# Closings and sort stream moved ahead in a tick schedule, rectifyings moved back in ScalarE's queue

## What was changed

`START[o]` is the first tick of attention o's slot; the second layer of image f (f up to 6) is attention 2f + 2.

- The closings of images 0 to 4 go from ticks 3 to 7 of slot 2f + 4 to tick 12 of slot 2f + 3 and the four behind it, 7 ticks earlier; that of image 6 goes from tick 255 to 250; those of images 5 (217) and 7 (271) stay.
- The sorts start 8 ticks behind their closing instead of 10, with image 5's 3 later than that. Their first ticks were 83, 115, 147, 179, 211, 238, 265, 281, with the end at 301; they become 74, 106, 138, 170, 202, 228, 258, 279, with the end at 299.
- On ScalarE the rectifying of a tick's first row is done behind the take-over of the weighted sums, the evacuation of similarities and the late stage part, instead of ahead of them; that of its second row behind the row maxima's transposes, the projections, the differences and the sort's own exponentials, instead of ahead of them.

No arithmetic is added or removed.

```diff
         for f in range(B):
-            s0 = START[2 * f + 4] if f < B - 3 else START[13] if f == B - 3 else START[15] if f == B - 2 else END
-            CLOSE_AT.append(place("close", f, list(range(s0 + 3, s0 + 8)), CLOSE))
+            s0 = START[2 * f + 3] + 12 if f < B - 3 else {B - 3: START[13] + 3, B - 2: START[15] - 2, B - 1: END + 3}[f]
+            CLOSE_AT.append(place("close", f, list(range(s0, s0 + 5)), CLOSE))
...
-        SORT_AT = [CLOSE_AT[f] + 10 for f in range(B)]
-        SORT_AT[B - 3] = (SORT_AT[B - 4] + SORT_AT[B - 2]) // 2
+        SORT_AT = [CLOSE_AT[f] + 8 for f in range(B)]
+        SORT_AT[B - 3] += 3
         SORT_AT.append(SORT_AT[-1] + 20)
...
                 for d in attend_at(tick):
                     exponential(HEADS * d)
                     exponential(HEADS * d + 1)
-                for n in scores_at(tick)[:1]:
-                    if rectified(n // 2):
-                        rectify(n // 2)
                 for q, step in project_at(tick):
                     if step == 0:
                         take_pv(q)
...
                     stage_late(tick - 1, *STAGE[tick - 1])
+                for n in scores_at(tick)[:1]:
+                    if rectified(n // 2):
+                        rectify(n // 2)
                 for d in attend_at(tick):
                     exponential(HEADS * d + 2)
...
                 for d in attend_at(tick):
                     exponential(HEADS * d + 3)
-                for n in scores_at(tick)[2:3]:
-                    if rectified(n // 2):
-                        rectify(n // 2)
                 for q in rows_at(tick):
                     max_rows(q)
...
                 for u, p in PIECE_AT.get(tick, ()):
                     piece(u, p)
+                for n in scores_at(tick)[2:3]:
+                    if rectified(n // 2):
+                        rectify(n // 2)
                 if tick in LAST_AT:
                     last_piece(*LAST_AT[tick])
```

## The program it belongs to

```python
x = x + conv_block(layernorm_c(x))     # 8 images, 128 x 32 x 32
#   t = silu(bn(cv1(x)));  ys = [t[:, :64], t[:, 64:]]
#   for i in range(2):                 # layers
#       z = silu(bn(conv3x3(ys[-1])))
#       q, k, v = split(qkv(z));  a = softmax(q.T @ (k + r) * 16 ** -0.5)
#       ys.append(ys[-1] + silu(bn(m_cv2(v @ a.T))))
#   return silu(bn(cv2(concat(ys))))
t = tokens(x)                          # (8, 1024, 128)
t = t + ffn(layernorm_t(t))
#   sim = einsum(t @ W_q, keys)        # 2 sides, 8 heads, 64 keys
#   sx, sy = top16(sim[0]), top16(sim[1])
#   scores, idx = top16(sx[:, None] + sy[None, :])
#   h = softmax(scores) * gelu(t @ down[idx]);  out = h @ up[idx]
```

## Baseline

| what | value |
|---|---|
| time, median of 3 runs | 2032.18 us (2030.56 to 2033.56) |
| profiled execution: its own time, its span | 2024.92 us, 2023.1 us |
| TensorE matmul (PE) busy | 1576.9 us, 78% |
| VectorE (DVE) busy | 1455.7 us, 72% |
| ScalarE (ACT) busy | 1029.4 us, 51% |
| GpSimd (POOL) busy | 600.4 us, 30% |
| chain that ended last, by engine | PE 49%, DVE 30%, ACT 8%, issue 7% |

### Its profile

One profiled execution on the slowest core, in us unless ns is written; L12 is line 12 of the kernel. 1 busy time (PEld: TensorE's weight loads), 2 busy tenths in 40 slices (PEclk: granted clock), 3 DMA queues, 4 the chain that ended last, 5 costly groups with the idle time before them and its releaser, 6 DMA issues.

```text
span 2023.1 us, 30454 instructions
## 1 busy us (share of the span) xinstructions
PE 1576.9 (78%) x7623; PEld 572.9 (28%) x7746; DVE 1455.7 (72%) x8751; ACT 1029.4 (51%) x1935; POOL 600.4 (30%) x1047
## 2 busy tenths in 40 slices
PE   2768997899998888888988788878787867856332
PEld 1422232233333232322332233223232212222111
DVE  3124745566668786678777877887778968899996
ACT  0001662454655665657676757676766654632211
POOL 5010011110121433224342434243423432344443
PEclk9995997999999998899989998999899987976565
DMA  1020211212204030313031302222020020000000
GB/s 42 21 47 27 43 23 46 49 33 58 48 20 82 21 41 6 55 43 71 1 60 42 70 1 42 50 49 43 27 35 32 12 50 6 27 1 11 1 12 11
DMA packets 42729, 68.73 MB, mean 34 GB/s; under 512 B 11092, under 2 KB 17720, under 8 KB 42552
## 3 DMA queue, kind: packets, MB, share of 16 engines
q1 hardware_dynamic: 42552, 66.77, 15.8%
HBM read 43.28 MB, written 22.94 MB: 33 GB/s over the span
## 4 chain that ended last, share of the span: by engine, by line
PE 49%; DVE 30%; ACT 8%; issue 7%; DMA 3%; SPq 2%; another core or an unknown queue 1%; POOL 0%; ACTq 0%; POOLq 0%; DVEq 0%
PE PS L1191 8%; PE PS L1219 7%; PE PS L1209 7%; PE PS L1272 6%; DVE simr L964 4%; DVE srt L969 4%; DVE candr L984 3%; PE PS L1148 3%; ACT P L800 3%; DVE candr L996 3%; DVE srt L958 3%; DVE rel L1020 2%; DMA part_scratch<-parts 2%; DVE top L978 2%; DVE mx L1023 2%
## 5 line engine op out<-in xcount | busy, mean ns | idle before, releaser
L800 ACT ACTIVATE P<-PS 128x512 f32<-128x512 f32 x1024 | 566.7, 595 | 139.2 <-PE PS L1209 108.8
L1209 PE MATMUL PS<-Qs,Ks 128*128 128x512 bf16 x908 | 358.1, 398 | 89.1 <-ACT P L800 86.3
L1191 PE MATMUL PS<-Ks,Qs 128*128 128x512 bf16 x698 | 281.0, 406 | 84.5 <-DVE mx L1020 41.5
L1023 DVE TENSOR_REDUCE mx<-PS 128x1 f32<-128x512 f32 x384 | 247.0, 684 | 136.1 <-PE PS L1191 112.3
L782 ACT ACTIVATE rel<-PS 128x512 f32<-128x512 f32 x320 | 191.3, 598 | 257.3 <-PE PS L1191 253.1
L1020 DVE CUSTOM_DVE_ANT_0 rel<-rel,PS 128x512 f32<-128x512 f32 x320 | 217.2, 679 | 113.6 <-PE PS L1191 75.5
L1219 PE MATMUL PS<-P,vt 128*32 128x512 f32 x2048 | 285.4, 631 | 0.4
L1209 PEld LDWEIGHTS PS<-Qs,Ks 128*128 128x128 bf16 x1024 | 103.5, 102 | 542.5 <-ACT P L800 414.1
L1148 PE MATMUL PS<-sim_w,TC 128*128 128x512 f32 x256 | 168.9, 748 | 58.7 <-ACT sim L755 53.7
L964 DVE MATCH_REPLACE8 simr<-srt,sim 128x64 f32<-128x64 f32 x1024 | 200.2, 208 | 0.0
L1191 PE MATMUL PS<-Kd,Qs 128*128 128x512 bf16 x319 | 128.2, 402 | 39.3 <-ACT P L800 20.1
(11 more groups left out here) (168 smaller groups left out, 2141.7 us busy)
## 6 DMA issues: line engine op xcount, KB each, us to landing
part_scratch<-parts SPq DMA_DIRECT2D x48, 256.0 KB, 2.2
Qs<-part_scratch SPq DMA_DIRECT2D x96, 128.0 KB
Ks<-part_scratch SPq DMA_DIRECT2D x96, 128.0 KB
xc<-in_x SPq DMA_DIRECT2D x8, 512.0 KB, 4.6
t_scratch<-T SPq DMA_DIRECT2D x8, 512.0 KB, 3.0
T_res<-t_scratch SPq DMA_DIRECT2D x8, 512.0 KB, 5.1
X_res<-in_x SPq DMA_DIRECT2D x8, 512.0 KB, 5.8
out_dram<-late SPq DMA_DIRECT2D x16, 256.0 KB, 2.0
```

Source lines behind the costliest of these rows:

```text
L800: act.activation(P[:, d % 2, n % HEADS, :], PS[:, ST[n % 2], :], ACT.Exp, scale=float(HD) ** -0.5).then_inc(p_ready, 1)
L1023: dve.tensor_reduce(mx[:, q % 2, row, kh:kh + 1], PS[:, MX[kh], :], AX.X, ALU.max).then_inc(mx_done, 1)
L1191: pe.matmul(PS[:, MX[kh], :], Qs[o % 2][:, h, q0:q0 + 128], keys_of, start=True, stop=True).then_inc(mx_ready, 1)
L1209: pe.matmul(PS[:, ST[n % 2], :], Ks[s][:, h, 128 * c:128 * c + 128], half_of(Qs[s][:, h, :], half), start=True, stop=True).then_inc(st_rea ...
```

## Expected

It took TensorE as the fuller engine in the middle and VectorE as full at the end, with the sort setting the end. Sum: 2032.2 - 34.4 + 4.6 = 2002 us, range 1978 to 2024.

## On the chip

Slower: a run takes 0.65% more time than it did.

| | before | after |
|---|---|---|
| time, median | 2031.75 us | 2041.99 us |
| runs | 2016.97 to 2037.38 | 2026.61 to 2056.41 |
| ratio | | 1.0065, 95% interval 1.0035 to 1.0094 |
| span of the profiled execution | 2023.1 us | 2034.1 us |

By this ratio the kernel became slower by 0.65%, about 13 us.

What follows compares the result with a forecast made beforehand.

Steps and rivals of the forecast that it cites:

- the 4.6 forecast: On TensorE, where the moved sort work lands: 2.67 tiles at 1.71 us for a tile's two similarity matmuls add 4.6 us.
- the end is VectorE's: In the last stretch VectorE is full, 79 of 80 us busy, and the sort sets the end.
- 34 us less there: At the end, 2.67 sort tiles done ahead, at 12.9 us each, take 34 us of VectorE work out.
- the largest step: Sort work leaving the end goes to earlier ticks with VectorE about a fifth free, costing only 4.6 us of TensorE.
- The idle fifth: In the middle VectorE is busy 158 of 200 us, so about a fifth of its time is free for sort work.
- moved, not removed: Closings at new ticks: the next stage step on TensorE awaits their results before the similarities do, so nothing is counted.
- the rectifyings' order: ScalarE's queue: other work fills some waiting, VectorE's row maxima get tiles later; plus and minus 0, perhaps a few us gained.
- Its strongest way to slower: Late second rectifying holds VectorE and next scores 0.4 us in some 160 ticks, 64 us: 2066 us; slower given 0.11.

## Looking back

### Why the prediction was wrong

- It forecast 2002 us, 1.5% faster; the kernel took 2041.99 against 2031.75 us, 0.65% slower (0.35 to 0.94%). The main cause: the moved work is paid for where it lands. The 30 us that the earlier sort saves at the end are spent before it, where the trace loses 37 us instead of the 4.6 forecast: 16 us up to the second half of the seventh attention, where the sort runs 2.25 tiles ahead of its old place, and 21 us behind that, where the closings stand at new ticks. These ticks cost 0.96% (0.62 to 1.31%), about 20 us, with nothing else changed. How the 21 us divide among the parts of the change is not settled. The rectifyings' new order, by itself 0.74% faster (0.37 to 1.11%), did not make up for the loss.
- Right: the end is VectorE's, and work moved out of it shortens it. It foresaw 34 us less there; from the last half of the last attention to the first sorted tile of image 7 the trace has 66.7 us instead of 96.6, so 30.
- Wrong, the largest step: that this work goes to ticks where VectorE has a fifth of its time free and costs only TensorE's 4.6 us for the similarities. The idle fifth was read in a stretch at 1300 to 1500 us, but there the amount of sort work per tick does not change; what changes is the stretch from about 540 to 735 us, which gets 2.25 tiles more. With the closings moved and the sorts left at their old ticks the trace lost 4 us up to the second half of the seventh attention, with the sorts ahead as well 27; with the rectifyings moved too it lost 2 and 16. So the sort's work cost some 15 to 23 us there, where 4.6 were counted. In which ticks of the stretch it stood made no difference: with the first nine left as they were and the others fuller, the loss was 27 again. In the full change VectorE became busy for 45.7 of 47 us in the first half of the sixth attention. The 4.6 us were also short as TensorE's own price: the 1.71 us taken for a tile's two matmuls is one of them, which the profile lists as two instructions. All 64 tiles had 168.9 us, 2.6 each, so 7 us.
- Idle time of VectorE there is not free time. With 225 more MAX8 in nine of those ticks and nothing else, 27.9 us of VectorE work in a stretch where it had been busy 57.5 of 90.5 us, everything behind came 13.6 us later, and the kernel took 1.13% longer (0.59 to 1.68%). TensorE, ScalarE and VectorE take turns in each row, so a longer VectorE delays the next score matmul even where the busier engine is TensorE (84 of the 90.5 us): its weight loads waited 8.4 us for row maxima instead of 3.1, while VectorE's own wait for scores fell from 20.0 to 12.2 us. The Trainium skill, in "Perfetto Trace Analysis", section "Identifying the Most-Contended Engine", calls occupancy a fair measure for VectorE of how close the engine is to roofline. By that measure, 64% here, VectorE was not at its limit, and half of the added work was added time all the same.
- Wrong: that the closings are moved, not removed, and so count for nothing. With their new ticks and the old sorts the kernel was 0.96% slower. The 32 ticks of two attentions took 218.9 us in that trace instead of 212.9. In the five ticks that one closing left, VectorE had been busy for 28.6 of 31.8 us; with 9.2 us less of TensorE's work they became 5.6 us shorter. In the five that it entered, 12.0 us more of TensorE's work made them 11.4 us longer, though TensorE had been idle for 7.5 of 28.9 us there. Over four closings 19.8 us were given back and 41.3 us added. The granted clock in the ticks entered was 0.92 instead of 1.00, which by an estimate (0.08 of their 40.3 us) is at most 3 of the 11.4 us. Why TensorE's idle time there took nothing in is not shown. The prediction asked who needs the closing's results; what it left out is the price of the work itself in the ticks that it leaves and in those that it enters.
- Wrong in size: the rectifyings' order was counted as zero. By itself it took 0.7%, about 15 us: ScalarE's wait ahead of the rectifyings fell from 253 to 167 us over the whole span. The first move alone gave 0.9999, so the gain needs the second one. With the closings and sorts moved, the kernel with both moves (1.0065) cannot be told from the one with none (1.0046), and the cause of that is not settled.
- Its strongest way to slower, VectorE held up by late rectifyings, is there as a wait (29 us became 80 between 900 and 1700 us) but was not what made the kernel slower: with the rectifyings undone and the schedule kept, it was still 0.46% slower than before (0.08 to 0.83%).

### What to carry to other kernels

Before moving work ahead into "idle" time, read the stretch that receives it, not one like it, and take an engine's idle time as free only where no other engine waits for that engine in each round: here half of the added VectorE work became added time. Work that moves without changing is not free: price it in the place that it leaves and in the one that it enters. Here four moved closings gave back 20 us in the ticks that they left, which VectorE nearly filled, and added 41 us in those that they entered. When a change has several parts, time each alone: here one part made 0.7% by itself and another cost 1.0%, which the time of the whole does not tell.

### What the hardware showed that was not expected

A MAX8 of 64 elements is listed with about 0.21 us each, but in a run of them VectorE starts one each 0.13 us (16 in 2.08 us), and 225 more added 27.9 us of busy time, 0.124 us each: the length of a run, not the mean of one, is its price.
